# Attention head by head with probabilities in 24 slots, gates and ranks in the ring of shifted scores, and the identity added to the expert matrices

### What does this kernel compute?

```python
x = x + xattn(ctx_1024, layernorm(x))        # x, ctx: (8, 512, 256), fp32
x = x + ffn(layernorm(x))

# xattn(encoded, decoded): 16 heads of 16 columns
q, k, v = decoded @ Wq.T + bq, encoded @ Wk.T + bk, encoded @ Wv.T + bv
z = softmax(q @ k.T per head) @ v            # no scaling of the scores
return layernorm(z + decoded) * gamma + beta

# ffn(x): 8 experts, one for each token
scores = x @ gate_w.T
onehot = one_hot(argmax(scores, -1))
return x + einsum(x @ expert_w[e], onehot)   # so the output is x1 + n + n @ W_e, n = layernorm(x1)
```

### Which lines change?

The order of the shifted scores inside a group goes from k-tile by k-tile to head by head. The probabilities get 24 slots of one head and k-tile each (before: 3 steps of 4 heads), and the product with v of group G is made in the loop of group G + 1. A unit of the maxima covers one head and two q-tiles, and its two products are issued apart, between the shifted ones. The gate scores of a tile and the ranks of a batch go into the same bank as a tile's transposes, in the ring of three banks, and ScalarE copies them all to SBUF in one instruction (`xs`), from which VectorE reads. The last group stays in the old order; its last rows are made on VectorE with two fused operations. `beta` is added to the residual rows ahead of time. The identity is added to each expert matrix on GpSimd, so that the product gives n + n @ W; ScalarE's `keep_sum` falls away, and `finish` adds the loaded row. GpSimd cuts two expert matrices a group in four groups, before one a group in eight.

```diff
@@ -59,28 +59,49 @@
     NS = NT + E
     ID, RW = D, D + 1
     REGION = NT * P + P
-    STEPS = 3
-    XR, RR, RP = 4, 6, 12
...
+    def entry_tiles(n):
+
+        return n < NT, 1 <= n <= NT, n >= TT + 1 and (n - TT - 1) % TT == 0
+
+    def entry_cols(n):
+
+        tile, gated, ranked = entry_tiles(n)
+        low = 0 if tile else D if gated else D + E
+        return low, D + E + (TT + 1) * E if ranked else D + E if gated else D
+
...
+    def score_of(G, h, n):
+
+        return ("st", G, n, h) if G == GALL - 1 else ("st", G, h, n)
+
+    st_order, slot_of, slot_after, free = [], {}, {}, [(slot, 0) for slot in range(SLOTS)]
     for G in range(GALL):
-        for kt in range(TT):
-            st_order += [("st", G, kt, h) for h in range(HG)]
-            if G >= 3 and kt == 0:
-                st_order.append(("xt", G - 3))
-            if G + 2 < GALL:
-                mx_order.append(("mx", G + 2, 2 * kt))
-            if G >= 7 and G % 4 == 3 and kt == 3:
-                mx_order.append(("ps", (G - 7) // 4))
-            if G >= 3 and kt == 3:
-                mx_order.append(("gt", G - 3))
-            if G + 2 < GALL:
-                mx_order.append(("mx", G + 2, 2 * kt + 1))
-    st_order += [("xt", T) for T in range(GALL - 3, GALL)]
-    mx_order += [("gt", T) for T in range(GALL - 3, GALL)] + [("ps", B - 1)]
-    mx_at = {entry: n for n, entry in enumerate(mx_order)}
+        for h in range(HG):
+            for n in range(TT):
+                entry = score_of(G, h, n)
+                st_order.append(entry)
+                slot_of[entry[1:]], slot_after[entry[1:]] = free.pop(0)
+                if n == 2 and G < GALL - 1:
+                    free += [(slot_of[at[0], k, at[1]], TT * at[0] + at[1] + 1) for at in values_in(G, h) for k in range(HG)]
+            if G == GALL - 1:
+                free += [(slot_of[at[0], k, at[1]], TT * at[0] + at[1] + 1) for at in values_in(G, h) for k in range(HG)]
+            st_order += [("xt", n) for n in entries_in(G, h)]
+    st_order += [("xt", n) for n in range(NT - 3, NT + 2)]
     st_at = {entry: n for n, entry in enumerate(st_order)}
...
 
-        probs = work[:, 0:STEPS * HG * S].rearrange("p (g h q) -> p g h q", g=STEPS, h=HG)
-        off[0] = 8192
-        x_res = [take(D) for _ in range(XR)]
-        xT = take(2 * KC * P).rearrange("p (t c s) -> p t c s", t=2, c=KC)
-        scores = take(TT * E).rearrange("p (t e) -> p t e", e=E)
+        LOW = 15
+        probs = [work[:, i * S:(i + 1) * S] if i < LOW else work[:, 8192 + (i - LOW) * S:8192 + (i - LOW + 1) * S] for i in range(SLOTS)]
+        off[0] = 8192 + (SLOTS - LOW) * S
+        x_res = [weights[:, i // KC, i % KC, :] for i in range(XR)]
+        XW = D + E + (TT + 1) * E
+        xs = take(XS * XW).rearrange("p (i w) -> p i w", i=XS)
 
         pad_row = work[:, 7680:7680 + RW]
...
@@ -495,7 +524,7 @@
             def load_row(i):
                 base = sp.value_load(base_tab[0:1, i:i + 1], min_val=0, max_val=E * REGION - P)
                 if i >= RP:
-                    sp.wait_ge(basis_done, i - RP + 1)
+                    sp.wait_ge(result_done, (i - RP) // 2 + 1)
                     sp.wait_ge(targets, (i - RP) // 2 + 1)
                 sp.dma_start(row_in[i % RP], sorted_scr[bass.ds(base, P), :]).then_inc(row_loaded[i % RP], LOADS)
...
+            def add_beta(T):
+                pool.wait_ge(x_res_in[T % XR], LOADS * (T // XR + 1))
+                nc.gpsimd.tensor_tensor(x_res[T % XR], x_res[T % XR], beta_bc[:, :], ALU.add).then_inc(x_beta, 1)
+
...
+            def add_identity(c):
+                if c == 0:
+                    pool.wait_ge(experts_in, LOADS)
+                diagonal = experts[:, c, :].rearrange("p (e d) -> p e d", d=D)[:, :, c * P:(c + 1) * P]
+                nc.gpsimd.tensor_tensor(diagonal, diagonal, identity[:, :].rearrange("p (a d) -> p a d", a=1).broadcast_to([P, E, P]),
+                                        ALU.add).then_inc(experts_added, 1)
 
             def cut_expert(e):
...
             for G in range(GALL):
+                copy_v(G)
                 if G + 1 < GALL:
                     low_shift(G + 1, (G + 1) % 2)
-                    copy_v(G + 1)
+                if G >= 1:
+                    add_beta(G - 1)
+                if 3 <= G < GALL - 1:
+                    y_scale(G - 3)
+                    make_x1(G - 3)
                 if G >= 2:
+                    add_z(G - 2)
+                if G in (18, 19):
+                    add_identity(G - 18)
+                if 20 <= G and G % 4 < 2 and G < 28:
+                    for e in range(2):
+                        cut_expert(2 * ((G - 20) // 4 * 2 + G % 4) + e)
+                if G >= GALL - 2:
                     y_scale(G - 2)
                     make_x1(G - 2)
-                if 20 <= G < 20 + E:
-                    cut_expert(G - 20)
-                if G >= 1:
-                    add_z(G - 1)
-                if G >= 8 and G % 4 == 0:
-                    scatter((G - 8) // 4)
-
...
+            def exponent(G, h, kt):
+                n = st_at["st", G, h, kt]
+                slot, after = slot_of[G, h, kt], slot_after[G, h, kt]
+                act.wait_ge(st_ready, n + 1)
...
+                if n in (LOW, HG * TT):
+                    for side in range(2):
+                        act.wait_ge(op_stored[side][n // LOW - 1 if n == LOW else 1], STORES * (B // 2))
+                if after:
+                    act.wait_ge(pv_done, after)
+                nc.scalar.activation(probs[slot], st_bank("st", G, h, kt), ACT.Exp).then_inc(exp_done, 1)
+
+            def take_entry(n):
+                act.wait_ge(st_ready, st_at["xt", n] + 1)
+                if n > XS:
+                    act.wait_ge(equal_done, (n - XS - 1) // TT + 1)
+                if entry_tiles(n)[2] and n >= TT + 1 + 2 * TT:
+                    act.wait_ge(count_done, (n - TT - 1) // TT - 1)
+                low, high = entry_cols(n)
+                nc.scalar.activation(xs[:, (n - 1) % XS, low:high], st_bank("xt", n)[:, low:high], ACT.Copy).then_inc(exp_done, 1)
 
             for G in range(GALL):
-                for kt in range(TT):
-                    for h in range(HG):
-                        exponent(G, kt, h)
-                        if kt == 0 and h == 2 and G + 1 < GALL:
+                soon = G in (0, GALL - 2)
+                for i in range(HG):
+                    for j in range(TT):
+                        exponent(*score_of(G, i, j)[1:])
+                        if G + 1 < GALL and i == (0 if soon else 1) and j == 0:
                             high_shift(G + 1, (G + 1) % 2)
-                        if kt == 1 and h == 1 and G >= 1:
-                            take_zT(G - 1)
-                    if kt == 0 and G >= 3:
-                        take_xT(G - 3)
+                    for n in entries_in(G, i):
+                        take_entry(n)
+                    if G == GALL - 1 and i == 1:
+                        take_zT(G - 1)
+                if 1 <= G < GALL - 1:
...
-            def keep_sum(q):
-                if q >= 2:
-                    act.wait_ge(result_done, q - 1)
-                for j in range(2):
-                    nc.scalar.activation(basis[q % 2][:, j, :], row_in[(2 * q + j) % RP][:, 0:D], ACT.Identity,
-                                         scale=rs4[:, q % 4, 2, j:j + 1], bias=rs4[:, q % 4, 1, j:j + 1]).then_inc(basis_done, 1)
...
+                at = PAIRS * TT * (h % 2) + TT * (h // 2) + 2 * (unit % 2)
+                nc.vector.reduce_max(row_max[:, i, at:at + 2], mx_bank(G, unit), AX_X).then_inc(max_done, 1)
...
+            def gate_scores(b):
+                return xs[:, TT * (b % 2):TT * (b % 2) + TT, D:D + E]
 
             def find_best(b):
-                dve.wait_ge(max_done, mx_at["gt", TT * b + TT - 1] + 1)
-                nc.vector.reduce_max(best, scores, AX_X).then_inc(best_done, 1)
+                dve.wait_ge(exp_done, st_at["xt", TT * b + TT] + 1)
+                nc.vector.reduce_max(best, gate_scores(b), AX_X).then_inc(best_done, 1)
...
-                dve.wait_ge(max_done, mx_at["ps", b])
+                n = TT * (b + 1) + 1
+                here = xs[:, (n - 1) % XS, D + E:]
+                dve.wait_ge(exp_done, st_at["xt", n] + 1)
+                dve.wait_ge(count_done, b)
                 nc.vector.tensor_tensor(places[:, :, :], here[:, 0:TT * E].rearrange("p (t e) -> p t e", e=E),
                                         over_tiles(count[:, b % 2, :]), ALU.add).then_inc(places_done, 1)
-                nc.vector.tensor_tensor(count[:, (b + 1) % 2, :], count[:, b % 2, :], here[:, TT * E:(TT + 1) * E], ALU.add).then_inc(max_done, 1)
...
+            for G in range(GALL - 1):
+                b = (G - 8) // TT
                 for unit in range(2 * HG):
                     if G + 2 < GALL:
                         row_maxima(G + 2, G % 2, unit)
-                    if unit == 0 and 1 <= G < GALL - 1:
```

(192 more changed lines are left out.)

193 lines of the change are left out of this document (70 added, 123 removed).

### What did one profiled run look like?

How to read it: one execution, slowest core, us unless ns; L and a number is a source line. 1 busy time by engine, 2 the same in 40 slices (tenths; PEclk the granted TensorE clock), 3 DMA queues, 4 the chain that set the end, 5 groups by cost and what they waited for, 6 DMA issues and landing times.

```text
span 693.5 us, 10541 instructions
## 1 busy us (share of the span) xinstructions
PE 567.0 (82%) x3052; PEld 287.5 (41%) x3052; DVE 497.1 (72%) x995; ACT 413.1 (60%) x805; POOL 298.2 (43%) x513
## 2 busy tenths in 40 slices
PE   5999969989988888988899898898988896066661
PEld 4788834333333333333333333343333222055551
DVE  6988786897786887787777777868778312557771
ACT  5556625876675665675666566656657552067781
POOL 8122140253342643553353364637446425315554
PEclk9999975998797998998987888979889555569997
DMA  8799934325222233222255232223321100234431
GB/s 258 251 345 336 300 121 132 89 65 151 57 70 57 88 77 84 76 76 65 56 147 148 72 89 58 64 57 91 98 56 44 27 1 15 83 81 139 144 113 38
DMA packets 62598, 74.92 MB, mean 108 GB/s; under 512 B 21966, under 2 KB 37710, under 8 KB 62288
## 3 DMA queue, kind: packets, MB, share of 16 engines
q1 hardware_dynamic: 59088, 65.86, 32.7%
q0 software_dynamic: 3456, 8.41, 3.3%
HBM read 46.95 MB, written 28.33 MB: 109 GB/s over the span
## 4 chain that ended last, share of the span: by engine, by line
PE 57%; DVE 22%; issue 11%; ACT 5%; POOL 1%; DMA 1%; SPq 1%; ACTq 0%; POOLq 0%; DVEq 0%
PE ps L1357 18%; PE ps L1342 16%; DVE row_max L872 11%; PE ps L1237 9%; PE ps L1217 7%; DVE zt L956 5%; ACT work L811 3%; PE ps L1366 2%; PE ps L1263 2%; DVE work L1139 2%; ACT xfT_hi L819 1%; PE ps L1373 1%; PE ps L1268 1%; PE ps L1280 1%; DVE work L858 1%
## 5 line engine op out<-in xcount | busy, mean ns | idle before, releaser
L773 ACT ACTIVATE work<-ps 128x512 f32<-128x512 f32 x512 | 276.7, 600 | 173.3 <-PE ps L1342 173.1
L872 DVE TENSOR_REDUCE row_max<-ps 128x2 f32<-128x1024 f32 x256 | 308.1, 1210 | 98.0 <-PE ps L1237 97.3
L1342 PE MATMUL ps<-q_op,k_op 50*128 50x512 f32 x512 | 210.0, 523 | 3.3 <-ACT work L773 1.8
L1237 PE MATMUL ps<-k_op,q_op 48*128 48x512 f32 x512 | 175.4, 496 | 17.3 <-DVE row_max L872 17.0
L1357 PE MATMUL ps<-work,v_aug 128*32 128x512 f32 x1024 | 165.2, 723 | 15.0 <-issue 15.0
L1342 PEld LDWEIGHTS ps<-q_op,k_op 50*128 50x128 f32 x512 | 95.6, 218 | 175.1 <-ACT work L773 103.4
L1237 PEld LDWEIGHTS ps<-k_op,q_op 48*128 48x128 f32 x512 | 89.4, 217 | 37.8 <-DVE row_max L872 30.9
L673 POOL DMA_INDIRECT out<-q_free,work x40 | 39.4, 985 | 48.7 <-DVE q_free L1187 41.4
L593 POOL TENSOR_TENSOR z_sb<-zt,recip 128x256 f32<-128x256 f32 x32 | 19.9, 622 | 88.0 <-DVE recip L959 88.0
L548 POOL TENSOR_TENSOR shift_parts<-maxT,shift_parts 128x32 fp32r<-128x32 f32 x32 | 8.2, 256 | 101.7 <-ACT shift_parts L708 101.6
L956 DVE STREAM_TRANSPOSE zt<-zT 128x256 f32<-128x256 f32 x64 | 38.9, 611 | 17.4 <-ACT zT L763 17.4
(11 more groups left out here) (157 smaller groups left out, 827.4 us busy)
## 6 DMA issues: line engine op xcount, KB each, us to landing
op_scr<-parts SPq DMA_DIRECT2D x32, 512.0 KB, 4.0
q_op<-op_scr SPq DMA_DIRECT2D x64, 128.0 KB, 2.7
k_op<-op_scr SPq DMA_DIRECT2D x64, 128.0 KB, 2.9
k_free<-sorted_scr SPq DMA_DIRECT2D x40, 128.5 KB, 2.1
work<-in_ctxT SPq DMA_DIRECT2D x8, 512.0 KB, 5.5
work<-in_x SPq DMA_DIRECT2D x8, 512.0 KB, 5.9
q_op<-op_scr SPq DMA_DIRECT2D x64, 64.0 KB, 2.5
k_op<-op_scr SPq DMA_DIRECT2D x64, 64.0 KB, 2.9
```

What stands on the lines that cost most here:

```text
L773: nc.scalar.activation(probs[:, s % STEPS, h, :], st_bank("st", G, kt, h), ACT.Exp).then_inc(exp_done, 1)
L872: nc.vector.reduce_max(row_max[:, i, unit:unit + PAIRS * TT + 1:PAIRS * TT], mx_bank("mx", G, unit), AX_X).then_inc(max_done, 1)
L1237: ins = nc.tensor.matmul(bank[:, par, :], q_op[rows_of, pair, qt * P:(qt + 1) * P], k_op[rows_of, pair, :], start=True, stop=True)
L1342: nc.tensor.matmul(bank, k_op[rows_of, pair, kt * P:(kt + 1) * P], q_op[rows_of, pair, :], start=True, stop=True).then_inc(st_ready, 1)
```

### How fast was the old version?

| | before |
|---|---|
| median of 3 runs | 695.31 us (693.07 to 698.54) |
| the profiled execution | 695.26 us, span 693.5 us |
| TensorE (PE) busy | 567.0 us (82%) |
| VectorE (DVE) busy | 497.1 us (72%) |
| ScalarE (ACT) busy | 413.1 us (60%) |
| GpSimd (POOL) busy | 298.2 us (43%) |
| mean granted TensorE clock | 0.848 |

### What happened to the run time?

The kernel now needs 13.4% less time.

| | before | after |
|---|---|---|
| median of all timed executions | 698.29 us (687.55 to 708.14, 10) | 603.84 us (593.62 to 633.35, 10) |
| ratio after / before | | 0.8656, 95% interval 0.8572 to 0.8741 |
| the profiled execution | 695.26 us, span 693.5 | 610.94 us, span 609.1 |
| mean granted clock in it | 0.848 | 0.892 |

Medians here are of all executions, while the ratios compare those within 1.5% of each kernel's fastest one. The profiled execution after is 7 us above the median; its trace accounts for 84 us.

The account below looks back on a forecast made before the run. TensorE was taken as nearest its limit in the attention groups (busy 368 of 415 us), the 3.46 us pair cycle as setting the expert stage. 695.3 - 16 - 13 = 666 us; predicted 667 us, range 644 to 695.

Parts of the forecast that it names:

- the idle time that comes back: Attention groups: a third of TensorE's 47 us idle time was to be won by the new order, about 16 us.
- the clock: TensorE's granted clock, mean 0.87 in the attention groups: no gain in the sum, a fall only if the kernel got slower.
- the kept sum: Expert stage: removing ScalarE's 1.08 us takes a pair of blocks from 3.46 to 2.75 us, 13 us for about 19 pairs.
- the products with v were to stop waiting for exponentials: Attention groups: product with v uses probabilities a whole group old, so waits for no exponential; no size of its own.
- slower rival: Attention groups: bank pair held longer, TensorE stalls, clock falls; 415 us grows 6%, 25 us, to 707 us; chance 0.10 for slower.
- the next limit: Expert stage without the kept sum: GpSimd's output stores, 2.58 us a pair, or VectorE, 2.4 us of each 3.46.
- The longer way of the shift keeps it from being more: Attention groups: ScalarE's shift part, after the fifth exponential not the third, helps limit the gain to about 16 us.
- GpSimd has room: GpSimd can take the two additions of the identity and the doubled cutting of matrices; no time charged.
- The handover, nothing: Between attention and expert stages: a shorter last row against added hops through ScalarE, net nothing.

### Why was the prediction wrong?

Forecast were 667 us in a range of 644 to 695; measured were 603.84. The direction was right. Three terms of the sum were mis-sized or missing: the idle time that comes back, the clock, and the last two groups, all too small; a fourth, the kept sum, was too large.

**The main cause is that TensorE's in-order stream no longer stands behind small products, and that its clock is higher with them out of the way.** Before, each group's gate products took one of the two bank pairs of the row maxima. They waited for ScalarE's copy of the tile's transposes, made just before, and then for VectorE, which had a copy of 0.17 us to do for that one entry, but queued behind a reduction of 1.2 us; TensorE, in order, could neither start the next score products nor the shifted ones behind them. With gates and ranks moved to the ring of shifted scores, made one tile later and read from SBUF, and the rest of the kernel as before but for the places of VectorE's batch steps and of the scatters, the kernel went from 695.3 to 644.8 us (ratio 0.9336, 0.9121 to 0.9551), and a full-clock group from 13.3 to 12.1 us. That is half of the whole gain. How much of it belongs to the other ring and how much to the later gate products was not separated. With z copied one exponential earlier and the identity in the matrices as well the ratio was 0.9135 (called three parts below), and with GpSimd's scatters split over two groups besides (four parts) 0.8714, 603.4 us, against 0.8656 for the whole change; the intervals of the last two overlap.

**"A third of the idle time comes back, 16 us": this step failed first.** The prediction had two waits before it, 11.2 us for the reductions at the score products and 9.3 us at the gate products, out of 47 us of idle time, and gave back 16. The trace of before had the rest as well: 13.7 us ahead of the first product with v of a group, 8.3 us for ScalarE's copy ahead of the gate products, 2.8 us at the ranks. The five add up to 45 us and the change touches each of them. In the kernel after the idle time in the groups is 9.9 us: 37 us came back, not 16. One reason that the prediction gave was also wrong: the products with v were to stop waiting for exponentials. The trace of before lists no such wait for them; theirs was for the copy of z, and it went when that copy alone was made earlier.

**The clock was left out of the likeliest case.** The prediction let it fall in its slower rival and kept it in the forecast. From 130 us to the last maxima the mean clock rose from 0.87 to 0.93, and about the same products kept TensorE busy for 338.6 us and not 366.3: 28 us less, as much as the whole forecast. An estimate from these rows (busy time times what the clock lacks to 1.00) puts 366.3 x 0.13 - 338.6 x 0.07 = 24 us of it down to the clock; the rest is busy time that is shorter at full clock too, 11.3 us a group against 11.7. The Trainium skill, TensorE: Matmul & The Clock Gate, section "HAM oscillation — how this bites in real kernels", counts half of the time spent at half rate as lost, which is the same reckoning.

With only the gates and ranks moved, the idle time in the groups was still 37.5 us of the 46.9, but the clock was 0.95 and TensorE busy 37.5 us less. Before, the clock changed inside most groups: every fourth took 16.5 us at about 0.80, next to groups of 13.3 us at full clock. The same page, section "A second HAM failure mode: psum-queue depth-cycling", describes TensorE idling briefly between groups of products often enough that its clock goes to and fro between its two levels; the trace of before agrees, with single waits of at most 1.3 us at 0.87. But the amount of idle time does not give the clock. In the kernel before with only the copy of z made earlier it was 33.8 us at 0.86, in the kernel with the four parts 17.0 us at 0.98, and in the kernel after with ScalarE's part of the shift moved ahead 19.5 us at 0.86. What decides it stays open.

**The last two groups were not in the sum.** They have no score products, and ran at 0.55 before and 0.93 after: 36.8 and 25.5 us with about as many products (129 and 131), 11 us. Counted to the end of the last product with v, at 580.5 and 505.7 us, it is 10 us. Most of it does not need the head-by-head order: with the four parts alone the last product with v ended 28.9 us after the last maxima, against 37.3 before and 27.2 after, though at a clock of 0.72 in the 25.5 us behind those maxima. Why the clock is higher there was not tested.

**The kept sum: the term that left was right, the next limit was not, and the gain was smaller.** Forecast were 13 us, from a pair in 2.75 us in place of 3.46, with GpSimd's stores or VectorE as the next limit. The last stage, from the row load that stands first in the chain of waits to the end, fell by 8.3 us in the trace. ScalarE's 1.08 us a pair did leave the cycle, but the row buffers are now held until the result is done, and the loads came onto the chain of waits of the kernel after:

```profile
561.14 0.63 DVE q_free L1253
...
563.45 3.11 DMA k_free<-sorted_scr
...
569.83 0.62 DVE q_free L1253
...
571.74 3.53 DMA k_free<-sorted_scr
```

From result to result that is 8.7 us for three pairs, 2.9 us each. With the identity in the matrices and nothing else changed, the stage was 9.6 us shorter in the trace and the median 9.5 us lower, while the timed ratio of 0.9983 (0.9935 to 1.0031) does not show the gain. That part stays unsettled.

**"The longer way of the shift keeps it from being more": half right.** ScalarE's part of the shift now follows a group's fifth exponential, not the third, and the shift is what TensorE now waits for, 8.2 us in 9 places. But the earliest place is worse: with ScalarE's part behind the first exponential those waits went and the kernel took 662 us, because ScalarE then stood 32.8 us for VectorE's maxima with exponentials behind it, and TensorE 15.0 us for ScalarE. The places between were not tried.

**"GpSimd has room": by its share, yes, but the order in its stream counts.** With the three parts, and all four scatters of a batch in one lump ahead of the shift's second part, TensorE waited 10.2 us for the shift and the clock in the groups was 0.93. Splitting the scatters over two groups brought 2.2 us, 0.98, and 25 us of time by the medians (29 by the ratios). "The handover, nothing" came out about right: 26.6 us before and 26.5 after, or 26.1 and 24.8 counted from the last product with v.

**The spreading of single products and the head-by-head order gave nothing that the time shows.** A plain step takes 2.6 us in either order, and with the products in pairs again the kernel took 591.4 us against 603.8 (its four executions 587.8 to 594.1, the ten of the kernel after 593.6 to 633.4). Why the pairs are no worse, and perhaps better, was not looked into. The head-by-head order with its lag does remove one wait: the score products waited 11.2 us for VectorE's reductions before, 10.1 with gates and ranks moved and 10.6 with the four parts, but 0.8 in the kernel after and 1.9 with its products in pairs. So the slower rival (a bank pair held longer) did not come about. A full-clock group takes 11.4 us on average after (22 groups) against 11.7 with the four parts (26 groups); the ratios, 0.8656 and 0.8714, do not separate the two kernels.

A full-clock group is now bound by TensorE, busy 11.26 of 11.30 us, with VectorE close behind at 10.88, so there is no more idle time to win in it.

### What carries over to other kernels?

An engine that works in order pays for the slowest reader of any ring that it writes, so small results belong in the ring whose reader is ahead, not in the ring of the busiest engine, and a step behind the copy that they read (the two were changed together here). When a change acts on stalls, add up all waits that it touches, and give TensorE's clock a term and a range of its own: here it was worth some 24 us beside 37 of idle time, and it did not follow the idle time alone. The place of a small operation in another engine's stream (a scatter ahead of the shift, a copy ahead of exponentials) can be worth more than its duration: splitting lumps of four scatters of about 1 us each moved the time by 25 us.

### What was not expected of the hardware?

One stall can cost more behind it than itself. In the kernel after TensorE stood for 3.2 us at 340 us, and the whole group behind it, with no idle time, took 18.94 us at a granted clock of 0.50 where groups at 1.00 take 11.3 us. Another such group, at 182.5 us, stood behind a stall of 1.3 us. This does not follow each time: in the same kernel with the products in pairs a stall of 2.9 us at the same place was followed by a group of 12.6 us at 0.86.

Where the long stall came from is argued, not tested: the store of the shift ahead of it took 6.1 us where the median of the transfers to and from that scratch is 2.0, and it was issued 6.5 us after the load of the expert matrices (2 MB, 8.4 us to land). The longest wait for the shift in three other kernels also came in the group that followed this load: 2.9 us in the kernel after with its products in pairs, 3.7 in the kernel before with gates moved, z copied earlier and the identity added, and 2.2 in that kernel with the scatters split. Much of the spread of the kernel after, 593.6 to 633.4 us, goes with the mean clock of the execution (0.923 at 593.6 and 0.847 at 633.4).
